# TensorE's program of four edge passes, written out step by step instead of looped

### Which function is being tuned?

```python
# attention layers (2 heads, then 1); m, s, out per destination node
e = el[src] + er[dst]
e = jnp.where(e > 0, e, NEG_SLOPE * e)
m = jax.ops.segment_max(e, dst, num_segments=num_nodes)
ex = jnp.exp(e - m[dst])
s = jax.ops.segment_sum(ex, dst, num_segments=num_nodes)
out = jax.ops.segment_sum(z[src] * (ex / s[dst])[:, :, None], dst, num_segments=num_nodes)
# sum layers (two)
agg = jax.ops.segment_sum(x[src], dst, num_segments=n)
```

### What was edited?

The helper `in_order` calls the slot's function for every slot with plain numbers, so that no loop instruction, loop register or register comparison is issued. TensorE's program in `edge_pass` uses it in all four passes; its 112 slots a pass are written out one after the other. The order of its matmuls, the waits and the other engines' programs are as before.

```diff
+def in_order(total, unroll, body):
+
+    for s in range(total):
+        body(s, s % unroll, s // unroll)
...
             if attend and TURNED == 2:
                 flip(0, 0)
-            unrolled(pe, SLOTS, RING, slot, 4, 4)
+            in_order(SLOTS, RING, slot)
```

### What does the profiler show before the change?

One profiled execution on the slowest core, in us unless ns is written; L12 is line 12 of the kernel. 1 busy time (PEld: TensorE's weight loads), 2 busy tenths in 40 slices (PEclk: granted clock), 3 DMA queues, 4 the chain that ended last, 5 costly groups with the idle time before them and its releaser, 6 DMA issues. The chain is left out here.

```text
span 7506.3 us, 86034 instructions
## 1 busy us (share of the span) xinstructions
PE 4150.2 (55%) x18333; PEld 2761.1 (37%) x18333; DVE 3876.8 (52%) x10890; ACT 2164.0 (29%) x6875; POOL 3679.3 (49%) x3694
## 2 busy tenths in 40 slices
PE   2555555555564555555555974555555755555558
PEld 1344444444443333333332462222222522222236
DVE  5555555655564555555556763444434444344346
ACT  0455555555533334333432220000000400000004
POOL 1344444444415445444442206666766166666651
PEclk8666677777786777777777986766666866677679
DMA  2222222222213333333332033333333133332222
GB/s 68 84 76 75 78 77 78 78 78 78 78 60 92 84 84 85 85 86 85 85 86 73 6 105 87 86 87 86 90 89 87 62 87 89 87 87 86 86 74 71
DMA packets 285595, 601.88 MB, mean 80 GB/s; under 512 B 70343, under 2 KB 143621, under 8 KB 285526
## 3 DMA queue, kind: packets, MB, share of 16 engines
q0 software_dynamic: 169408, 465.22, 22.9%
q1 hardware_dynamic: 106038, 126.74, 5.3%
q10 hardware_dynamic: 10080, 9.18, 0.4%
HBM read 554.68 MB, written 46.19 MB: 80 GB/s over the span
## 5 line engine op out<-in xcount | busy, mean ns | idle before, releaser
L842 POOL DMA_INDIRECT work<-rows_gat,idx_ring x1760 | 1748.3, 993 | 2089.1 <-ACT arena L1116 1298.9
L842 POOL DMA_INDIRECT work<-rows_gin,idx_ring x1760 | 1771.8, 1007 | 1227.2 <-issue 1012.9
L1044 PE MATMUL psum<-work,hot 128*128 128x256 f32 x3520 | 1400.9, 518 | 1295.5 <-issue 836.3
L1044 PE MATMUL psum<-arena,hot 128*128 128x258 f32 (+1 forms) x3520 | 1284.6, 501 | 1369.2 <-DVE arena L904 1270.7
L904 DVE SCALAR_TENSOR_TENSOR arena<-arena,step_same,psum 128x256 f32 x1760 | 845.1, 480 | 1575.3 <-remote 544.8
L1044 PEld LDWEIGHTS psum<-work,hot 128*128 128x128 f32 x3520 | 730.1, 240 | 1966.3 <-issue 1419.2
L1044 PEld LDWEIGHTS psum<-arena,hot 128*128 128x128 f32 x3520 | 779.9, 246 | 1677.9 <-DVE arena L904 845.3
L904 DVE SCALAR_TENSOR_TENSOR arena<-arena,psum 128x129 f32 (+1 forms) x2640 | 955.5, 390 | 845.9 <-remote 610.7
L1093 ACT ACTIVATE arena<-hot,arena 128x128 f32<-128x128 f32 x2640 | 793.3, 387 | 412.6 <-issue 382.0
L1116 ACT ACTIVATE arena<-work,arena 128x129 f32<-128x129 f32 (+1 forms) x2640 | 891.9, 425 | 11.1
L1082 ACT COPY idx_ring<-step_idx 128x8 int32 (+1 forms) x444 | 84.7, 193 | 2597.3 <-DMA work<-rows_gin,idx_ring 2494.5
(11 more groups left out here) (236 smaller groups left out, 3301.3 us busy)
## 6 DMA issues: line engine op xcount, KB each, us to landing
arena<-dl_rows SPq DMA_DIRECT2D x220, 256.0 KB
work<-rows_gat,idx_ring POOLq DMA_INDIRECT x1760
work<-rows_gin,idx_ring POOLq DMA_INDIRECT x1760
rows_gat<-work SPq DMA_DIRECT2D x49, 130.0 KB, 1.8
rows_gat<-work SPq DMA_DIRECT2D x49, 129.0 KB, 2.1
x_rows<-arena ACTq DMA_DIRECT2D x49, 128.0 KB, 2.2
work<-x_rows SPq DMA_DIRECT2D x49, 128.0 KB, 2.1
x_rows<-arena SPq DMA_DIRECT2D x49, 128.0 KB, 1.9
```

Source lines behind the costliest of these rows:

```text
L842: nc.gpsimd.indirect_dma_start(ring[:, c, j], None, table, bass.IndirectOffsetOnAxis(ap=idx_ring[:, c, j:j + 1], axis=0)).then_inc(rows_in ...
L1044: nc.tensor.matmul(sums(j), pick[:, (c - 2) % RING, j], rhs, start=True, stop=True)\
```

### How fast was the old version?

| what | value |
|---|---|
| time, median of 3 runs | 5861.25 us (5856.53 to 5864.81) |
| span of the profiled execution | 7506.3 us |
| PE busy (matmul / weight load) | 4150.2 us, 55% / 2761.1 us, 37% |
| DVE busy | 3876.8 us, 52% |
| ACT busy | 2164.0 us, 29% |
| POOL busy | 3679.3 us, 49% |
| DMA | 601.88 MB, mean 80 GB/s |
| instruction queues (q8 and q14) | 69 packets, 0.75 MB |

### Faster or slower?

About level: a run takes 0.26% more time than it did.

The changed kernel takes 5879.74 us in the median of 12 runs (5868.52 to 5889.07); in the same rounds the kernel before takes 5863.51 us. The ratio is 1.0026, with a 95% interval of 1.0018 to 1.0034: slower by a quarter of a per cent, some 16 us, where 5851 us was forecast.

What follows compares the result with a forecast made beforehand. VectorE was taken to bound e1 and GpSimd's gathers e3 and e4; removing 104 TensorE loop turns at 0.1 us each gave 5861 - 10 = 5851 us, range 5785 to 5890 us.

Steps and rivals of the forecast that it cites:

- VectorE sets the pace of e1: In e1 VectorE, not TensorE, bounds a group: about 11.5 us each, 1270 us for 110 groups.
- profiling inflated the trace: In e1, most of VectorE's 6.74 us idle wait per 18.28 us group was taken for an effect of profiling.
- If 0.1 us of each turn is left uncovered: TensorE's loop turns, 104 in all four passes: removing them gains 104 x 0.1 = 10 us, an estimate.
- The additional gain of 44 us: Register arithmetic inside slots might delay VectorE 0.2 us in each of 220 attention groups; removing it gives near 5807 us.
- The way to the other side: Late program fetch stalls TensorE 0.4 us in each of 220 attention groups: 88 us, 5949 us; slower by over 0.2%: 0.22.
- e3 and e4 do not care about TensorE: In e3 and e4 GpSimd's gather every 1.25 us sets about 10.0 us a group, 1100 us a pass, whatever TensorE does.
- e2: Attention pass, counted with e1 in 220 groups: possible 0.2 us gain or 0.4 us fetch stall per group.

### Why was the prediction wrong?

**The main cause.** TensorE's program, written out, has to be fetched while it runs: 112 more instruction packets of 16 KB, 86 of them in the two attention passes, and 46 of these in e1, the pass with two heads. A packet occupies a DMA engine for 0.98 us (median; 0.88 to 1.64), a packet of a gather for 0.16 us. In e1, gathers that had an instruction packet beside them landed 0.60 us later than others of the same place in their group (0.64 us with only the attention passes written out). VectorE, which in e1 has hardly any slack (898 of 950 us busy), then waits for the rows. Most packets bring no wait; but in each of the two traces with e1 written out four waits, of 0.78 to 2.10 us, ended within 3 us after the start of a packet, and three of them (1.92, 1.98 and 2.10 us) are longer than any wait for these rows in the traces with e1 looped, after its first four slots (at most 1.40 us).

The wait is the smaller part: between 350 and 1414 us these waits sum to 10.9 us in the changed kernel and to 9.6 us in the kernel before. TensorE has nothing to do meanwhile (2.81 us in the slot of the 1.92 us wait), its granted clock falls from 2.4 to 1.2 GHz for part of the next slots (a slot is the work of one group), and VectorE waits for TensorE. A slot of e1 at the full clock takes 10.25 us on average, one below it about 11.5 us. The looped kernel's own waits of about 1.05 us each brought three or four slots below the full clock and cost some 3.4 us; the waits of 1.92 and 1.98 us each brought eight and cost 10.3 us, while that of 2.10 us brought one and cost 3.6. What all slots below the full clock took beyond 10.25 us is 45.1 us in the trace of the kernel before, 52.5 us in that of the changed one and 61.4 us with only the attention passes written out, where e1 as a whole is 8.7 and 16.8 us longer than before: nearly all that e1 lost in these traces lies in these slots. The timed runs of the changed kernel lost 16 us.

What shows it: with the attention passes alone written out the kernel lost as much as with all four (ratio 1.0033, 1.0021 to 1.0045), and the granted clock over the whole run fell from 0.815 to 0.8075 in the median; with the sum passes alone written out nothing was lost (0.9994). With TensorE's loops kept, but 55 copies of two 16 KB rows set beside e1's gathers, it took 5907.5 us (1.0068) at a clock of 0.800, and with rows of 512 bytes in the same places 5872.1 us (0.9999). So packets of that length are enough to bring about such a loss through the gathers, without any change to TensorE's program. The prices agree, too: 34 us over 110 copied rows are 0.31 us each, and 16 us over the 46 additional instruction packets of e1, if all the loss is put down to them, 0.35 us.

What stays inferred is that the packets make up all of the 0.26%. A program without loops and without fetches can't be had; with half of the turns gone nothing was lost, but that all turns gone would cost nothing by itself was not shown. The single traces scatter: with the short copies, where the timed runs lost nothing, 45 of 109 slots of e1 are below the full clock, against 32 before, 41 in the changed kernel, 45 with the attention passes written out and 76 with the long copies. And one of the long stretches, ten slots with the attention passes written out, begins with a wait of only 0.18 us, 10 us after the last packet; what set it off is open.

**VectorE sets the pace of e1, and profiling inflated the trace: right, but half of it was missed.** The prediction took a wait of 6.74 us off a traced group of 18.28 us. The second trace of the kernel before has a span of 5870.7 us and none of the long waits, so the long one was of that execution, not of profiling as such. Without it e1 takes about 10.7 us a group (1161.5 us over 109), not the 11.5 that was worked out by taking the wait off. At 10.25 us a quiet slot is close to the 8 x 1.25 = 10.0 us of GpSimd's gathers, and every 12 slots or so their landing is on the path (a wait of 1.05 us, with TensorE looped); the inflated trace hid that.

**"If 0.1 us of each turn is left uncovered", a gain of 10 us: wrong, the gain is nothing.** With 13 turns a pass in place of 26 the kernel took 5871.8 us beside 5874.5 us, ratio 1.0002 (0.9993 to 1.0012); by the forecast half of the turns were worth 5 us, a ratio of 0.9991. So the turns lie in TensorE's idle time. The additional gain of 44 us, 0.2 us of register arithmetic in each group of the attention passes, did not come either: with both written out they lost 17 us.

**The way to the other side named the fetch, but the wrong victim.** It was said that the program might be fetched too late and TensorE stand still for it, 88 us. TensorE did not, as far as the trace shows it: between the weight loads of its uninterrupted runs in e1 (24 in a row in each slot, 0.025 to 0.03 us apart) there are only three that start over 0.1 us after the one before, by 0.12 to 0.39 us, and each of the three comes within half a microsecond of a rise of the granted clock; the looped kernel has one such gap too. The step that failed was to price the instructions by whether they reach TensorE in time, and not by what they do to other transfers on the same DMA engines. The forecast put that at nothing, and the change came out some 16 us slower. The forecast gain of 10 us had nothing to set against it, so the direction came out wrong. That the time itself, 5879.7 us, lies within the range of 5785 to 5890 us speaks for no mechanism: the range holds gains and losses alike, and it stops short of the 5949 us of its own way to the other side.

The Trainium skill, "Runtime: NRT & Kernel Launch", section "Instruction fetch mechanics", says that instructions come in blocks of 16 KiB over a DMA queue of the sequencer's own, and that crossing a block is "mostly hidden". The trace agrees on the size (16,384 bytes a packet) and for TensorE itself; it differs in that gathers pay, 0.60 us when a packet lies beside them. The Trainium skill, "DMA: Bandwidth & Descriptors", section "Queues, rings and completion order", says that a DMA engine goes round its queues packet by packet and drains one before it turns to the next. The copies are in line with that: rows of 16 KB cost 34 us, rows of 512 bytes none.

**Right: e3 and e4 do not care about TensorE.** They are the sum passes, for which 1100 us each was forecast from GpSimd's 1.25 us a gather. All traces but the inflated first one have them at 1106.1 to 1109.9 us, and the 1.25 us holds there. e2, the attention pass with one head, did not care either, with 40 more packets (1143.1 us against 1144.1, one trace each): VectorE waits there for the gathers in nearly every slot in both kernels (170.8 us in 103 waits between 1600 and 2680 us of the changed one; over all slots of e1 and e2 it is 247.2 us there and 246.6 us before); that it catches up because its work in e2 is shorter is an inference.

### What carries over to other kernels?

Writing out one engine's program has a price that falls on others: its instructions come over the DMA engines, in packets six times as long as those of a gather, and whoever waits for a transfer that lands just in time pays. Before unrolling, ask which waits on transfers have no slack, and whether the loop's turns cost anything at all; here half of them cost nothing that could be measured. If a profiled span is far longer than the timed runs, take a second trace before working out a slot from it.

### What did the runs show of the hardware that was not expected?

A late landing costs several times its own length, since it goes through TensorE's clock: after an idle stretch of 2.81 us 10 matmuls took 4.65 us, where they take 2.87 us in slots at the full clock. How long it lasts varies: after waits of about 1.05 us mostly three slots (11 to 12.3 us, against 10.25) were below the full clock, but seven once with loops of 8 slots; after 1.92 and 1.98 us eight, and the two rows of eight agree slot by slot within 0.1 us; after 2.10 us one. Even with TensorE looped and no packet near e1 falls into the short form every 12 slots or so. A loop of TensorE of 8 slots, twice as long as before, was not fetched again at each turn: q8 had 27 packets for all passes, against 22.
